# A fused decoder layer: another root for the first norm, two weight products moved, and stack copies issued part by part

## The diff under test

The first norm's root: ScalarE takes sqrt(var + eps), VectorE a reciprocal and one Newton step. In the first half VectorE normalizes rows 0 and 1 and ScalarE rows 2 and 3, in two steps (minus the mean, then times the root). The two products of Wq and Wk go, the first behind a shorter warm-up and ahead of the first transposes, the second behind the second half's transposes; Wq and Wk are loaded between the two halves of x. A stack copy is issued when its own part is there, in another order, and W2 is loaded behind the first unit's copies. The two sums of |W2| move into attention slot 1, the totals one slot on.

```diff
-WARM = 38
+WARM = 24
...
-        DVE_ROOTS = ((0, 0), (0, 1), (2, 1))
+        DVE_ROOTS = ((2, 1),)
...
             for h in range(HALVES):
                 sp.dma_start(x_s[:, HB * h:HB * h + HB, :],
                              x[:, HB * h:HB * h + HB, :]).then_inc(ld_x[h], 16)
+                if h == 0:
+                    for w, src in ((wq_s, wq), (wk_s, wk)):
+                        sp.dma_start(w[:], src).then_inc(ld_wa, 16)
...
-            def stack(unit, side):
+            def stack(unit, side, j):
+
                 h, a = UNITS[unit]
-                sp.wait_ge(p3_ok, 4 * h + 2 * side + 2)
-                for c, j in enumerate((Q_PARTS, K_PARTS)[side]):
+                sp.wait_ge((p1_ok, p2_ok, p3_ok)[j], 4 * h + 2 * side + 2)
+                for c in range(COPIES):
+                    if (Q_PARTS, K_PARTS)[side][c] != j:
+                        continue
...
+            ffn_weights(0)
             for unit in range(len(UNITS)):
-                for side in range(2):
-                    stack(unit, side)
+                for side, j in ((0, 0), (0, 1), (1, 0), (0, 2), (1, 1), (1, 2)):
+                    stack(unit, side, j)
+                if unit == 0:
+                    ffn_weights(1)
...
+            def deviation(h):
+                cols = slice(HB * h, HB * h + HB)
+                act.wait_ge(mv_ok, HB * h + HB)
+                act.activation(root[:, 0, 0, cols], mv[:, 0, cols, 1], ACT.Sqrt, bias=eps_s[0:S, :]).then_inc(dev_ok, 1)
+
+            def first_norm():
+
+                deviation(0)
+                act.wait_ge(away_ok, 1)
+                for b in range(2, HB):
+                    act.activation(xn_s[:, b, :], x_s[:, b, :], ACT.Identity, bias=root[:, 0, 2, b:b + 1]).then_inc(mid_ok, 1)
+                act.wait_ge(begin_ok, 4)
+                for b in range(2, HB):
+                    act.wait_ge(mid_ok, b - 1)
+                    act.activation(xn_s[:, b, :], xn_s[:, b, :], ACT.Copy, scale=root[:, 0, 3, b:b + 1]).then_inc(xna_ok, 1)
...
+            act.wait_ge(eps_ok, 1)
+            act.activation(gelu_s[:], eps_s[:], ACT.Sqrt).then_inc(set_ok, 1)
             act.wait_ge(ld_q, 16)
             weight_high(0)
             weight_high(1)
+            first_norm()
+            rows_out(0)
             act.wait_ge(ld_k, 32)
             weight_high(2)
             weight_high(3)
-            rows_out(0)
+            weights_out(0)
             act.wait_ge(ld_v, 32)
             weight_high(4)
             first_part(0)
+            deviation(1)
...
             rows_out(1)
+            weights_out(1)
+            act.wait_ge(set_ok, 1)
+            act.activation(gelu_s[:], eps_s[:], ACT.Exp).then_inc(set_ok, 1)
             first_part(4)
...
+            def root_end(h):
+
+                cols = slice(HB * h, HB * h + HB)
+                y, done = root[:, 0, 1, cols], 4 * h
+                dve.wait_ge(var_ok, h + 1)
+                dve.wait_ge(dev_ok, h + 1)
+                dve.reciprocal(y, root[:, 0, 0, cols]).then_inc(begin_ok, 1)
...
             dve.wait_ge(ld_x[0], 16)
             for b in range(HB):
                 row_stats(0, b)
-            inverse_root(0, 0)
-            for b in range(HB):
+            root_start(0)
+            root_end(0)
+            for b in range(2):
                 normalize(xn_s[:, b, :], 0, b, xn_ok)
+            rows_low(0)
             dve.wait_ge(ld_x[1], 16)
             for b in range(HB, B):
                 row_stats(0, b)
-            rows_low(0)
-            root_guess(0, 1)
-            for i in range(3):
-                newton_step(0, 1, i)
+            root_start(1)
             remainder(0)
-            wait_root(0, 1)
+            root_end(1)
...
+            weight_sum(0, 0)
             for n in range(4, 8):
-                weight_sum(*divmod(n - 4, KD))
                 remainder(n)
+            weight_sum(0, 1)
...
+            pe.wait_ge(ld_wa, 32)
+            query_key_weights(0)
             pe.wait_ge(ld_eye, 16)
             rows_to_columns(0, 0, xnp_ok)
             for n in range(4):
                 query_key_block(n)
+            pe.wait_ge(wa_ok, 1)
             for b in range(HB):
                 value_rows(b)
             rows_to_columns(1, 0, xnp_ok)
+            pe.wait_ge(r1_ok, 3)
+            query_key_weights(1)
             for n in range(4, 8):
                 query_key_block(n)
...
-            pe.wait_ge(xnl_ok, 2 * KD)
-            pe.wait_ge(ld_wx, 64)
-            for m in range(KD):
-                query_key_weights(m)
```

More of the change, by code:

```diff
@@ L118, in build @@
         gelu_s = sb("gelu_s", [P, 1])
+        eps_s = sb("eps_s", [P, 1])
         tmp = sb("tmp", [S, 2, B])
@@ L201, in sems @@
             return [sem(n) for n in names.split()]
-        ld_eye, ld_x0, ld_x1, ld_q, ld_k, ld_v, ld_c, ld_s, ld_wx = sems(
-            "ld_eye ld_x0 ld_x1 ld_q ld_k ld_v ld_c ld_s ld_wx")
+        ld_eye, ld_x0, ld_x1, ld_wa, ld_q, ld_k, ld_v, ld_c, ld_s, ld_wx = sems(
+            "ld_eye ld_x0 ld_x1 ld_wa ld_q ld_k ld_v ld_c ld_s ld_wx")
         ld_x = [ld_x0, ld_x1]
@@ L209, in build @@
         warm_ok, ones_ok, vones_ok, mask_ok, ovz_ok = sems("warm_ok ones_ok vones_ok mask_ok ovz_ok")
+        eps_ok, away_ok, dev_ok, mid_ok, set_ok, begin_ok, xna_ok = sems(
+            "eps_ok away_ok dev_ok mid_ok set_ok begin_ok xna_ok")
         st_ok, mv_ok, var_ok, root_ok, proot_ok, xn_ok = sems("st_ok mv_ok var_ok root_ok proot_ok xn_ok")
@@ L262, in build @@
         HID = (6, 7)
+        WA_BANK = (4, 6)
         def score_bank(b, g):
@@ L293, in _ @@
             sp.dma_start(sel_s[:], select).then_inc(ld_s, 16)
-            for w, src in ((wq_s, wq), (wk_s, wk), (wvt_s, wv_t), (wout_s, w_out)):
+            for w, src in ((wvt_s, wv_t), (wout_s, w_out)):
                 sp.dma_start(w[:], src).then_inc(ld_wx, 16)
@@ L298, in _, with ffn_weights @@
                 sp.dma_start(dst[:], src).then_inc(ld_c, 16)
-            for i, (w, src) in enumerate(((w1_s, w1_t), (w2_s, w2_t))):
+            def ffn_weights(i):
+                w, src = ((w1_s, w1_t), (w2_s, w2_t))[i]
                 sp.dma_start(w[:].rearrange("p a b -> p (a b)"), src).then_inc(ld_w[i], 16)
-            def stack(unit, side):
+            def stack(unit, side, j):
                 h, a = UNITS[unit]
-                sp.wait_ge(p3_ok, 4 * h + 2 * side + 2)
-                for c, j in enumerate((Q_PARTS, K_PARTS)[side]):
+                sp.wait_ge((p1_ok, p2_ok, p3_ok)[j], 4 * h + 2 * side + 2)
+                for c in range(COPIES):
+                    if (Q_PARTS, K_PARTS)[side][c] != j:
+                        continue
                     if h == 0:
@@ L384, in _ @@
             pool.memset(warm_s, 0.0).then_inc(warm_ok, 1)
+            pool.memset(eps_s[:], EPS).then_inc(eps_ok, 1)
             pool.dma_start(eye_s[:], eye).then_inc(ld_eye, 16)
@@ L407, in _ @@
             pool.wait_ge(ld_c, 16 * 4)
-            pool.wait_ge(xn_ok, B)
+            pool.wait_ge(xn_ok, B - 2)
+            pool.wait_ge(mid_ok, 2)
             for b in range(B):
@@ L473, in _, with weights_out @@
             act.dma_start(bv_s[:], b_v.partition_broadcast(S)).then_inc(ld_v, 16)
+            def deviation(h):
[11 more added lines that the diff above has]
+                    act.activation(xn_s[:, b, :], xn_s[:, b, :], ACT.Copy, scale=root[:, 0, 3, b:b + 1]).then_inc(xna_ok, 1)
+            def weights_out(m):
+                act.wait_ge(wa_p, m + 1)
+                act.copy(wa_s[:, m, :], banks[WA_BANK[m]][:, 0:D]).then_inc(wa_ok, 1)
+            act.wait_ge(eps_ok, 1)
+            act.activation(gelu_s[:], eps_s[:], ACT.Sqrt).then_inc(set_ok, 1)
             act.wait_ge(ld_q, 16)
@@ L493, in _ @@
             second_part(7)
-            act.wait_ge(ld_wx, 64)
-            for m in range(KD):
-                act.wait_ge(wa_p, m + 1)
-                act.copy(wa_s[:, m, :], banks[m][:, 0:D]).then_inc(wa_ok, 1)
+            act.wait_ge(ld_wx, 32)
             act.copy(wout_h[:], wout_s[:]).then_inc(woh_ok, 1)
@@ L628, in _ @@
             context_out(B - 2)
+            act.wait_ge(set_ok, 2)
             act.activation(gelu_s[:], b1_s[:, 0:1], ACT.Gelu)
@@ L684, in wait_root @@
                     dve.wait_ge(root_ok, 11 * (DVE_ROOTS.index((n, h)) + 1))
-            def inverse_root(n, h):
-                root_guess(n, h)
-                for i in range(3):
-                    newton_step(n, h, i)
-                wait_root(n, h)
             def normalize(dst, n, b, signal):
@@ L724, in add_value_bias, with root_start @@
                                   bv_s[:].rearrange("p (h d) -> p h d", h=NH), ALU.add).then_inc(v_ok, 1)
+            def root_start(h):
+                spread(0, h)
+                cols = slice(HB * h, HB * h + HB)
+                dve.wait_ge(mv_ok, HB * h + HB)
+                if h == 0:
+                    dve.tensor_scalar(root[:, 0, 2, cols], mv[:, 0, cols, 0], -1.0, None, ALU.mult).then_inc(away_ok, 1)
```

(49 more changed lines are left out.)

## What the kernel has to compute

```python
x = x + attn(layernorm(x), w_qkv, b_qkv, w_out, b_out)   # x: 8 x 112 x 256, 16 heads, banded mask
x = x + xattn(layernorm(x), ctx, ctx, mask, Wq, Wk, Wv)  # ctx: 8 x 375 x 256
x = x + ffn(layernorm(x), W1, b1, W2, b2)                # ternary weights, gelu, 256 -> 1024 -> 256
# layernorm: (x - mean) / sqrt(var + 1e-5)
# xattn: dot = (q Wq^T)(k Wk^T)^T / sqrt(256), masked, softmax, times v Wv^T
# ternary(w): clip(round(w / mean|w|), -1, 1)
```

## Where the time went without the edit

| | |
|---|---|
| time, median of three | 155.86 us |
| profiled execution | 155.52 us, span 153.7 us |
| TensorE busy | 147.0 us (96%) |
| VectorE busy | 105.4 us (69%) |
| ScalarE busy | 74.3 us (48%) |
| GpSimd busy | 74.5 us (48%) |
| chain that ended last | TensorE 68%, VectorE 18%, ScalarE 3%, DMA 3% |
| granted TensorE clock, all stretches looked at up to 50 us | 1.00 |

### Profiler output for the unedited kernel

How to read it: one execution, slowest core, us unless ns; L and a number is a source line. 1 busy time by engine, 2 the same in 40 slices (tenths; PEclk the granted TensorE clock), 3 DMA queues, 4 the chain that set the end, 5 groups by cost and what they waited for, 6 DMA issues and landing times.

```text
span 153.7 us, 3857 instructions
## 1 busy us (share of the span) xinstructions
PE 147.0 (96%) x1441; PEld 125.2 (81%) x1441; DVE 105.4 (69%) x273; ACT 74.3 (48%) x167; POOL 74.5 (48%) x110
## 2 busy tenths in 40 slices
PE   6988989998999999999999999999999999999993
PEld 2435987987889889889887889888898988999792
DVE  0599989996567677687767365867578378649821
ACT  1414574753564464564464344433446978059300
POOL 3343181689710699997999967313701132010000
DMA  4999916666999499743333200110111000031022
GB/s 137 295 352 353 416 46 179 178 177 177 260 227 213 101 284 228 235 168 127 133 125 137 91 0 0 38 52 7 29 30 34 24 8 0 4 99 35 0 68 68
DMA packets 11882, 19.73 MB, mean 128 GB/s; under 512 B 1972, under 2 KB 8820, under 8 KB 11608
## 3 DMA queue, kind: packets, MB, share of 16 engines
q1 hardware_dynamic: 11128, 18.53, 40.2%
q10 hardware_dynamic: 704, 0.90, 2.1%
q0 software_dynamic: 32, 0.07, 0.1%
HBM read 12.15 MB, written 0.92 MB: 85 GB/s over the span
## 4 chain that ended last, share of the span: by engine, by line
PE 68%; DVE 18%; issue 4%; ACT 3%; DMA 3%; POOL 1%; ACTq 0%
PE bank L1000 11%; PE bank L1016 9%; PE bank L1089 9%; PE bank L1236 7%; PE bank L1127 5%; PE bank L1116 4%; PE bank L1297 4%; PE bank L1279 4%; PE bank L1290 3%; PE bank L1105 3%; DMA x_s<-x 3%; DVE hl_s L881 3%; DVE rest_s L700 2%; PE bank L1135 2%; DVE xn_s L693 2%
## 5 line engine op out<-in xcount | busy, mean ns | idle before, releaser
L516 ACT ACTIVATE pt_s<-bank 112x448 f32<-112x448 f32 x32 | 16.5, 542 | 15.9 <-PE bank L1116 15.8
L787 DVE TENSOR_REDUCE nmax<-bank 112x4 f32<-112x448 f32 x32 | 18.5, 614 | 1.5 <-PE bank L1105 1.5
L357 POOL TENSOR_SCALAR low_s<-w_s,thr 128x512 f32<-128x512 f32 x8 | 12.6, 1578 | 7.9 <-DMA k_st<-part_s 7.9
L440 POOL TENSOR_TENSOR x_s<-x_s,b_s 112x256 f32<-112x256 f32 x8 | 5.8, 729 | 21.7 <-DVE x_s L861 16.2
L647 DVE BATCH_NORM_STATS2 stats<-x_s 112x6 f32<-112x256 f32 x24 | 9.6, 422 | 6.1 <-DMA x_s<-x 5.5
L395 POOL TENSOR_TENSOR part_s<-rest_s,part_s 128x448 bf16<-128x448 f32 x8 | 8.5, 1059 | 9.4 <-ACT part_s L463 9.3
L1089 PE MATMUL bank<-k_st,q_st 96*112 96x112 bf16 x128 | 11.9, 215 | 0.7 <-issue 0.5
L358 POOL TENSOR_SCALAR w_s<-w_s,thr 128x512 f32<-128x512 f32 x8 | 12.5, 1568 | 0.0
L1236 PE MATMUL bank<-p2t_s,ctx_r 125*128 125x112 f32 x96 | 12.0, 275 | 0.0
L1089 PE MATMUL bank<-q_st,k_st 96*112 96x112 bf16 x128 | 11.9, 215 | 0.0
L1116 PE MATMUL bank<-ms_s,sel_s 128*112 128x112 bf16 x128 | 11.8, 215 | 0.0
(11 more groups left out here) (125 smaller groups left out, 368.3 us busy)
## 6 DMA issues: line engine op xcount, KB each, us to landing
ctx_t<-ctx_cols SPq DMA_DIRECT2D x4, 750.0 KB, 17.7
ctx_r<-ctx_rows SPq DMA_DIRECT2D x4, 750.0 KB
w_s<-w_t SPq DMA_DIRECT2D x2, 1024.0 KB, 11.1
q_st<-part_s SPq DMA_DIRECT2D x12, 112.0 KB, 2.3
k_st<-part_s SPq DMA_DIRECT2D x12, 112.0 KB, 2.3
q_st<-part_s SPq DMA_DIRECT2D x6, 224.0 KB, 4.0
k_st<-part_s SPq DMA_DIRECT2D x6, 224.0 KB, 5.9
x_s<-x SPq DMA_DIRECT2D x2, 448.0 KB, 5.8
```

Of the source, the lines that this page charges most:

```text
L357: pool.tensor_scalar(low_s[:, c % 2, :], wf[:, sl], thr[:, 2, i:i + 1], None, ALU.is_lt).then_inc(low_ok, 1)
L516: act.activation(pt_s[:, g, :, :], banks[2 + g % 2][0:S, 0:GH * S].rearrange("p (h s) -> p h s", h=GH), ACT.Exp, scale=DH ** -0.5).then_in ...
L787: dve.tensor_reduce(nmax[:, b % 2, GH * g:GH * g + GH], banks[score_bank(b, g)][0:S, 0:GH * S].rearrange("p (h s) -> p h s", h=GH), AX.X, ...
```

## Forecast, written ahead of the run

From 32.7 us the chain of waits was taken to run almost wholly through TensorE, handing earlier gains on nearly whole. Gains of 2.0 + 1.2 - 0.4 = 2.8 us gave 153.0 us, range 151.6 to 154.7.

## Measured

Faster: a run takes 1.3% less time than it did.

The changed kernel takes 153.83 us (median of four executions, 153.66 to 154.59) against 155.88 us of the kernel before: a ratio of 0.987, 95% interval 0.985 to 0.989, or 2.05 us less. The profiled execution took 153.75 us with a span of 151.9 us, against 153.7 us; the granted clock was 1.00 in both.

A forecast was written before the change was run, and what follows sets the result against it.

The forecast's parts named there:

- 2.0 us for the norm: First half: shorter root and rows split over two engines start transposes and first products some 2.0 us sooner.
- 1.2 us for the weight products: Ahead of the scores: moving both products of Wq and Wk forward, one into a 0.53 us gap, gains 1.2 us.
- 0.4 us lost to moved sums: Attention: two weight sums moved among the score maxima may hold up a score bank, costing 0.4 us.
- the root at 1.2 us less: First norm: variance to first normalized row, 2.76 us before, takes about 1.5 us, so 1.2 us less.
- the rows at 0.9 us less: First norm: four rows, 2.00 us on VectorE, take about 1.1 us with two on each engine.
- the path ahead of slot 0: Before the first scores: x landing, VectorE's statistics and root, normalization, transposes, products; gains there are handed on nearly whole.
- the clock ahead of the first half: First weight product: weights landing at 14 us and a clock drop give about 156.8 us; chance of slower 0.07.
- The stacks stay ahead: Stack copies: begun six us sooner, they stay ahead of a TensorE that is three us sooner.

## Review

### Why the prediction was right, and which of its terms was wrong

**The outcome.** I forecast 153.0 us, faster, from a sum of 2.0 us for the norm, 1.2 us for the weight products and 0.4 us lost to moved sums. The kernel took 153.83 us, 2.05 us less. The direction and the range held. That 2.05 us is so close to the first term is in part luck: the norm brought the first products 2.6 us forward, some of that was lost again, and in a kernel of its own the norm gained only 0.9 us.

**The main cause is the first norm.** With ScalarE's root, one Newton step in place of a guess and three, and two of four rows on ScalarE, the first half's normalized rows are complete at 9.52 us in place of 12.16 us, and the first query block starts at 10.63 in place of 13.24 us. With only the norm put back to its old form, and everything else of the change left in, the kernel took 156.17 us, a ratio to the kernel before of 0.9998 (0.998 to 1.0016): nothing of the gain is left. The new norm alone, in the kernel before, took 155.13 us, 0.9 us of gain: the norm is what the gain needs, but it isn't all of it. At the second attention slot (slot 1), in the profiled executions, the norm alone was 1.49 us ahead of the kernel before, the rest of the change alone 0.70 us, and both together 2.21 us. (These are single executions; the first query block by itself began anywhere from 10.55 to 11.01 us in the kernels that have the new norm.) I had the root at 1.2 us less and the rows at 0.9 us less. The chain from the variance to the root fell from 2.76 us to 1.2 us (7.41 to 8.58), 1.5 us less, and the rows from 2.00 to 0.9 us. Not all of this is fewer steps. Before, the root's last step took 0.61 us in place of 0.16 and the first row 1.03 us in place of 0.40, both beside GpSimd's work on the weights; the new order of ScalarE's list moved that work behind the rows. By these figures I estimate that about 1.1 of the 2.6 us came from there, and no run takes the order apart from the new root.

**The step that failed is the 1.2 us for the weight products.** I took them off the path because TensorE did them back to back ahead of the scores, and read the path ahead of slot 0 (the first attention slot) as TensorE's. In the kernel before TensorE was indeed last in slot 0, but by little: its value products ended at 35.31 us, VectorE's maxima at 34.52 us. And the chain of waits before came to the scores at 32.74 us from VectorE's last remainder (30.88 us), ScalarE's part of it and its copies of the products, and not from the products at 28.50 us. In the changed kernel TensorE did gain there: its first scores came 3.56 us sooner. But VectorE then came last: it ended the last remainder at 29.05 us, took a sum of 1.21 us and the value biases, and began the first maxima at 30.76 us, with the scores begun since 28.08 us. Slot 1 started 2.21 us sooner, and not 3.56. With both products put back to their old place, and the gap that they had filled taken up by idle products, the kernel took 153.88 us, a ratio of 0.986 (0.9842 to 0.9879) beside 0.987 of the change, and slot 1 began at 33.67 us beside 33.73: with the new norm in, the products' move was worth nothing that can be seen. With the old norm put back and the rest of the change in, slot 1 began 0.70 us sooner than before, with VectorE's maxima no sooner: so much, and not 1.2 us, was there to be had before VectorE came last. Nothing of it was left at the end: TensorE later idled 0.91 us, put down to no wait, and began slot 4 at 53.27 us, against 52.54 us before.

**What the moved product also did is keep TensorE occupied.** With the products back and the gap left empty, TensorE idled 1.58 us ahead of the second half's blocks. In three of ten executions the mean granted clock was then 0.987 to 0.989 and the time 155.3 to 155.6 us; the seven at 1.00 took 153.6 to 154.5 us. One of the three was profiled, and its granted clock was 0.50 from 24 to 26 us, behind this gap. The gap may not be the whole reason: a mean of 0.989 also came in single executions of kernels where it was filled (with the one sum moved, with the norm put back, with the stacks put back; 156.0 to 158.9 us), and these were not profiled. I had feared the clock ahead of the first half, where it did not fall: the weights landed at 8.16 us, just as the warm-up ended, and not at the 14 us that a slower kernel would have needed.

**The 0.4 us for moved sums left out the one that cost most.** The two sums of |W2| in slot 1 cost about 0.26 us: slot 1 ran 4.76 us (33.73 to 38.49) in place of 4.82 us, though a lone product of 0.32 us had moved out of it, and the chain of waits goes through one of them. The second sum of |W1|, moved behind the last remainder, stood in the open. Before, the sums lay between the remainders, 1.72 us apart (25.71, 27.44, 29.16, 30.88); with them out, the remainders came 1.2 to 1.6 us apart, with VectorE idle for 0.5 to 1.0 us ahead of the last three, waiting for ScalarE and GpSimd. With that one sum put into such a gap, the maxima and slot 1 came 1.44 us sooner, which shows the cost; but it was lost again (0.54 us of wait for a stack in slot 2, then a gap of 1.11 us that ended as the last stack landed and that the profile puts down to no wait), and in the total a gain is not shown: a ratio of 0.9835 (0.9795 to 0.9875), with the three executions at full clock between 153.05 and 154.37 us.

**"The stacks stay ahead" was right, but barely.** They were issued from 14.3 us in place of 21.1, and the last of them landed at 49.6 us, 0.9 us before slot 4 wanted it. By the waits, the early issue is what lets the head start through: in the kernel before with the norm alone, slot 1 began 1.5 us sooner, but slot 4 waited 1.24 us for the last stack and began only 0.10 us sooner (that execution took 155.86 us; the median was 155.13 us, a ratio of 0.9939, 0.9918 to 0.9959). Put back in the changed kernel, the old issue made it 154.32 us, a ratio of 0.9902 (0.9875 to 0.9929), with waits of 0.69 us in slot 0, where VectorE was last anyway, and 0.24 us in slot 4. The difference of 0.5 us is not clear of noise by the intervals; the waits are in the trace. So the norm makes the gain, and the early stacks keep part of it; with the norm in, the moved products added nothing that can be seen. How the 1.1 us between the norm alone and the whole change split between the stacks, the sums and the idle gap was not measured further.

### What to carry to other kernels

When a stage is moved forward, ask for each engine that feeds the next stage when it will be done, since the one that is last before is often not the one that is last after: here 3.56 us on TensorE became 2.21 us, because VectorE's list had not shrunk by as much. Work that fills the gaps of a waiting engine is free there and costs its full length once it is put behind the last wait. A transfer that lands just in time keeps the whole of an earlier gain hostage: move its issue with the work that reads it.

### What the runs showed of the hardware

**VectorE's row normalization took longer beside GpSimd.** Two rows took 0.73 us together, 0.41 us each, when GpSimd was idle (from 8.62 us). In the changed kernel's second half the pair from 15.48 us took 1.48 us; the chain has 1.07 us for the first and 0.40 us for the second, and GpSimd's third part ran from 15.44 to 16.48 us (GpSimd's timeline):

```profile
15.44 1.04 POOL L410 TENSOR_TENSOR part_s<-rest_s,part_s 128x448 bf16<-128x448 f32 x1 [1.29 <-ACT part_s L479]
```

In the kernel before the first of the four rows took 1.03 us and the others 0.40, and the root's last small step 0.61 us in place of 0.16, while GpSimd split weights from 9.38 to 10.79 us and then cleared a buffer until 11.05:

```profile
9.52 0.61 DVE L676 SCALAR_TENSOR_TENSOR root<-tmp,root 112x4 f32<-112x4 f32 x1
10.16 1.03 DVE L693 TENSOR_SCALAR xn_s<-x_s,mv,root 112x256 f32<-112x256 f32 x1
```

So the new order seems to have gained there too, as the weights were split later. The Trainium skill, "SBUF — State Buffer", section "SBUF: two separate sides", has this as an exclusive lock on a port pair that VectorE and GpSimd share, held for a whole instruction; the end of the first row within 0.2 us of GpSimd's fits that in part: a row that had begun only when GpSimd ended would have needed its 0.4 us from there. No run here changed only this overlap.

**A table load took 1.28 us, with no drain seen.** The load of the exponential's table started at 21.81 us, and the next activation stood at 23.11 us, 1.30 us later. It cost nothing there: ScalarE began the first part of the second half's first block 1.99 us after that block's first product (21.23 to 23.22 us), 1.97 us in the kernel before (23.07 to 25.04 us). The Trainium skill, "ScalarE: Activation LUTs", section "What ACT_TABLE_LOAD costs", gives 1.283 us for the load, which agrees, and a drain of about 1.38 us beside it, which this trace doesn't show.

**An idle TensorE may lose its clock, and not each time.** After 1.58 us of idle time the granted clock went to 0.50 in one profiled execution (both weight products back in their old place, the gap left empty), and after 1.57 us in another kernel's (the new norm alone) it was 1.00 from 20 to 30 us. The Trainium skill, "TensorE: Matmul & The Clock Gate", section "What's actually happening", has the two levels of 1.2 and 2.4 GHz; pairs of the same products began 0.75 us apart at the lower level and 0.41 us apart at the upper, a factor of 1.8, which agrees in the main.

**Issued earlier, the stack copies took longer to land.** Before, six copies took 3.9 us to issue and the median landing of those of 112 KB was 2.3 us; after, the median landings of the same copies were 4.1 us for queries and 3.6 us for keys, and issues that began 6.8 us sooner ended in a last landing only 1.6 us sooner. The mean busy share of the DMA engines was 1.00 to 1.13 from 28 to 48 us, where in the kernel before it was 0.64 to 0.76 from 24 to 40 us. So the transfers seem to set the pace, and not their issue; the 1,024 KB of W2, which now move behind the first unit's copies, are part of this load.
